# A transformer layer with linear attention and eight experts: one order of steps, one weight ring, and fourteen expert visits

## The edit

All of the kernel's work now stands in one list of steps, that every engine follows. Main tokens are normalized first; the prefix's follow between the first projections (px, pt), in bf16. The first three routed visits are merged step by step with the queries, attention (as, an, af) and the output projection; the other eleven with the shared expert, in proportion to a cost model of TensorE's time. There are 14 visits of fixed sizes, given greedily to the expert with most tokens left: the sum is 2,800 columns and 26 blocks. A visit that got no token has an index beyond the weights, and its gathers move nothing; TensorE still does its matmuls, on what its memory holds. All weights go through one ring of 11 pieces. Token numbers are scattered to DRAM instead of token rows, and the rows are gathered. The router's weights are the stationary operand (9 columns, the shared gate among them) and the tokens the moving one. Attention takes four heads of a chunk per step.

```diff
-VM = 384
-NFULL = 2 * NT // VM
...
-VSIZE = visit_sizes()
+VSIZE = [336, 336, 312, 296, 256, 256, 256, 256, 112, 104, 104, 80, 48, 48]
+VM = max(VSIZE)
...
+ABSENT = 64
+ORDER = [0, 1, 2, 3, 4, 5, 6, 7, 8, 9, 10, 11, 12, 13]
+EARLY = 3
...
+    main = []
+    turn = 0
+    for i in range(2 * H):
+        main.append(("q", i, 0))
...
+        if i >= 19:
+            main += attention_step(turn)
+            turn += 1
...
+    for fq in range(4):
+        main += [("wo", fq, ctg) for ctg in range(4)]
...
+    order = list(front)
+    visits = [("rx", ORDER[0], s) for s in range(VSUB[ORDER[0]])]
+    for k in range(EARLY):
+        visits += routed(k)
+    order += merge(main, visits)
...
+    visits = []
+    for k in range(EARLY, NV):
+        visits += routed(k)
+    order += merge(shared[:-9], visits)
...
+def attention_step(n):
+    steps = []
+    if n < 32:
+        steps.append(("as", n, 0))
+    if 1 <= n <= 32:
+        steps.append(("an", n - 1, 0))
+    if n >= 2:
+        steps.append(("af", n - 2, 0))
+    return steps
...
+def merge(one, two):
+    all_one, all_two = sum(map(cost, one)), sum(map(cost, two))
+    out, done_one, done_two, k = [], 0.0, 0.0, 0
+    for step in one:
+        out.append(step)
+        done_one += cost(step)
+        if step[0] == "wo" and step[2] < 3:
+            continue
+        while k < len(two) and done_two * all_one <= done_one * all_two:
+            out.append(two[k])
+            done_two += cost(two[k])
+            k += 1
+    return out + two[k:]
...
-                for ic in range(ICH):
-                    ins = t.matmul(PS[4][:, 0:NE], uslot(qc + 1, ic * 128, (ic + 1) * 128),
-                                   RT32[:, ic * NE:(ic + 1) * NE], start=(ic == 0), stop=(ic == ICH - 1))
+                for ic in range(ICH):
+                    ins = t.matmul(PS[4 + ct % 2][0:9, 0:128], RT32[:, ic * 9:(ic + 1) * 9],
+                                   xturn(ct, ic * 128, (ic + 1) * 128), start=(ic == 0), stop=(ic == ICH - 1))
...
+            def scores(n, i):
+                g, c = i // TCH, i % TCH
+                t.wait_ge(s_fin, 3 + g)
+                bank_free(t, n, 0)
+                t.matmul(PS[3][:, :], OAB[:, KM + g * NT + c * 128:KM + g * NT + c * 128 + 128], heads4(g, c),
+                         start=True, stop=True).then_inc(s_grp, 1)
...
+            def gather_piece(n, src, j, c, last, width=PIECE):
+                ring_free(n)
+                col = j * NIDX + c
+                g.indirect_dma_start(piece(n, width), None, src.ap(),
+                                     bass.IndirectOffsetOnAxis(ap=IDX[:, col:col + 1], axis=0),
+                                     bounds_check=last, oob_is_err=False).then_inc(s_piece[n % NRING], 16)
```

More of the change, by code:

```diff
@@ L24 @@
 ROPE_BASE = 10000.0
-N_PK, N_Q, N_K = 2 * KVH, 2 * H, 2 * KVH
-ROPE_LAG = 3
-VM = 384
-NFULL = 2 * NT // VM
[L37 to L48, removed]
@@ L51, with covers @@
-VSIZE = visit_sizes()
+VSIZE = [336, 336, 312, 296, 256, 256, 256, 256, 112, 104, 104, 80, 48, 48]
+VM = max(VSIZE)
 NV = len(VSIZE)
 VSUB = [(n + 127) // 128 for n in VSIZE]
+NBLK = sum(VSUB)
 VROW = [128 * sum(VSUB[:j]) for j in range(NV + 1)]
 NSLOT = VROW[NV]
+YROW = [sum(VSIZE[:j]) for j in range(NV + 1)]
+HP = 384
+def covers(sizes):
+    state = {c: [(c, 1)] for c in range(1, NE + 1)}
+    for s in reversed(sizes):
+        nxt = {}
+        for c, pairs in state.items():
+            for left, most in pairs:
+                nxt.setdefault(c, []).append((max(left + s, s + c), max(most, s + 1)))
+                taken = max(-(-left // c), most)
+                if c < NE and taken <= s:
+                    nxt.setdefault(c + 1, []).append((left + taken, max(most, taken)))
+        state = {}
+        for c, pairs in nxt.items():
+            best, kept = 1 << 30, []
+            for left, most in sorted(set(pairs)):
+                if most < best:
+                    kept.append((left, most))
+                    best = most
+            state[c] = kept
+    return min(left for pairs in state.values() for left, _ in pairs) > 2 * NT
@@ L56 @@
+assert covers(VSIZE)
 NU = SI // IFF
 PIECE = 2048
-THIRD = [(0, 4), (4, 8), (8, 11)]
 NRING = 11
-RATE = 0.325
-def make_schedule():
-    routed = [("rx", 0, s) for s in range(VSUB[0])]
-    for j in range(NV):
-        routed += [("rg", j, i) for i in range(IFCH)]
-        for ft in range(4):
-            routed.append(("rd", j, ft))
-            if j + 1 < NV and ft < VSUB[j + 1]:
-                routed.append(("rx", j + 1, ft))
+NGU, NDA = 2 * IFCH, 8
+NIDX = NGU + NDA + 4
+ABSENT = 64
+ORDER = [0, 1, 2, 3, 4, 5, 6, 7, 8, 9, 10, 11, 12, 13]
@@ new lines, with routed @@
+EARLY = 3
+def make_schedule():
+    front = []
+    halves = [("pt", i // 2, i % 2) for i in range(2 * TCH)]
+    items = [("mk", i, 0) for i in range(8)] + [("mv", i, 0) for i in range(TCH)]
+    front += [("px", 0, 0), ("px", 1, 0)]
+    for i, item in enumerate(items):
+        front.append(item)
+        if i == 0:
+            front.append(("t2", 0, 0))
+            front.append(("px", 2, 0))
+        if i == 4:
+            front += [("rk", 0, 0), ("gr", 0, 0)]
+        if i >= 4:
+            front.append(halves.pop(0))
+            if len(halves) % 2 == 0 and 8 - len(halves) // 2 + 2 < TCH:
+                front.append(("px", 8 - len(halves) // 2 + 2, 0))
+    while halves:
+        front.append(halves.pop(0))
+        if len(halves) % 2 == 0 and 8 - len(halves) // 2 + 2 < TCH:
+            front.append(("px", 8 - len(halves) // 2 + 2, 0))
+    for i in range(TCH):
+        front += [("pv", i, 0), ("ro", 0, i)]
+    front.append(("ex", 0, 0))
+    for i in range(8):
+        front.append(("pk", i, 0))
+        if i == 2:
+            front.append(("fx", 0, 0))
+        if i >= 3:
+            front.append(("ro", 1, i - 3))
+    front += [("ro", 1, i) for i in range(5, 8)] + [("ex", 1, 0)]
+    main = []
+    turn = 0
+    for i in range(2 * H):
+        main.append(("q", i, 0))
+        if i == 1:
+            main.append(("fx", 1, 0))
+        if i >= 1:
+            main.append(("ro", 2 + (i - 1) // 8, (i - 1) % 8))
+            if (i - 1) % 8 == 7:
+                main.append(("ex", 2 + (i - 1) // 8, 0))
+        if i >= 10 and (i - 10) % 8 == 0:
+            main.append(("fx", 2 + (i - 10) // 8, 0))
+        if 3 <= i <= 18:
+            k = i - 3
+            if k >= 1:
+                main.append(("sb", k - 1, 0))
+            if k <= 14:
+                main.append(("sa", k, 0))
+        if i >= 19:
+            main += attention_step(turn)
+            turn += 1
+    main += [("ro", 5, 7), ("ex", 5, 0)]
+    main += attention_step(turn)
+    turn += 1
+    main += attention_step(turn) + [("fx", 5, 0)]
+    turn += 1
+    while turn < 34:
+        main += attention_step(turn)
+        turn += 1
+    main.append(("xo", 0, 0))
+    for fq in range(4):
+        main += [("wo", fq, ctg) for ctg in range(4)]
+    def routed(k):
+        j = ORDER[k]
+        steps = [("rg", j, i) for i in range(IFCH)]
+        for ft in range(4):
+            steps.append(("rd", j, ft))
+            if k + 1 < NV and ft < VSUB[ORDER[k + 1]]:
+                steps.append(("rx", ORDER[k + 1], ft))
+        return steps
[4 more added lines that the diff above has]
+    order += merge(main, visits)
@@ L75, in make_schedule @@
         shared += [("sg", u, i) for i in range(IFCH)] + [("sd", u, ft) for ft in range(4)]
[L77 to L99, removed]
+    visits = []
+    for k in range(EARLY, NV):
+        visits += routed(k)
+    order += merge(shared[:-9], visits)
     ct = 0
-    while si < len(shared):
-        if shared[si] == ("sd", NU - 1, 0):
+    for step in shared[-9:]:
+        if step == ("sd", NU - 1, 0):
             order += [("cb", c, 0) for c in range(ct, TCH)]
             ct = TCH
-        order.append(shared[si])
-        si += 1
+        order.append(step)
         for _ in range(2):
@@ L119, with after @@
+STEP_PIECES = [pieces_of(step) for step in SCHED]
 PIECE0 = [sum(STEP_PIECES[:n]) for n in range(len(SCHED) + 1)]
-PIECE_READ = []
+def after(step):
+    return GROUP0[POS[step] + 1]
+FREED = []
 for _n, (_k, _a, _b) in enumerate(SCHED):
-    _g = GROUP0[_n]
-    if _k == "rg":
-        PIECE_READ += [_g + 1, _g + 2]
+    if _k == "mk" and _a % 2 == 0:
+        FREED.append(after(("pk", _a + 1, 0)))
+    elif _k == "mv" and _a == 0:
+        FREED += [after(("pv", TCH - 1, 0))] * 4
+    elif _k == "q" and _a % 2 == 0:
+        FREED.append(after(("q", _a + 1, 0)))
+    elif _k == "wo" and _b == 0:
+        FREED += [after(("wo", _a, 3))] * 4
+    elif _k == "rg":
+        FREED += [GROUP0[_n] + 1, GROUP0[_n] + 2]
@@ new lines, with bank_plan @@
+RBANK = [0, 1, 4]
+PAIRS = [[2, 3], [5, 6]]
+def bank_plan():
+    fills, plan, r, q = [0] * 8, [], 0, 0
+    for kind, a, b in SCHED:
+        if kind in ("mk", "mv", "pv", "pk"):
+            banks = [[2, 5, 6][a % 3]]
+        elif kind == "q":
```

(214 more changed lines are left out.)

1508 lines of the change are left out of this document (644 added, 864 removed).

## The computation

```python
def layer(x):
    xn = _layernorm(x, axis=-1)
    # linear attention: 16 heads, 4 kv heads, 128 wide, causal
    q, k, v = xn @ Wq.T, xn @ Wk.T, xn @ Wv.T           # split into heads
    q, k = rope(q), rope(k)
    qf, kf = elu(q) + 1, elu(k) + 1
    state, z = cumsum(kf[..., :, None] * v[..., None, :]), cumsum(kf)   # over tokens
    attn = (qf @ state / (qf @ z + EPS)) @ Wo.T
    # experts: 8 of inner width 1408, two per token; shared one of width 5632
    probs = softmax(xn @ router_w.T)
    top_w, top_i = top_k(probs, 2); top_w /= sum(top_w)
    expert_out[e] = (silu(xn @ w_gate[e]) * (xn @ w_up[e])) @ w_down[e]
    routed = sum(combine[e] * expert_out[e])
    shared = (silu(xn @ sw_gate) * (xn @ sw_up)) @ sw_down
    return x + attn + routed + sigmoid(xn @ shared_gate_w) * shared
```

## Baseline

| | before |
|---|---|
| time, median of 3 runs | 2968.37 us (2960.82 to 3034.93) |
| span of the profiled execution, slowest core | 2972.9 us |
| spans of the 8 cores in it | 2950.5 to 2972.9 us |
| TensorE matmul busy | 2405.8 us (81%), 13,508 matmuls |
| VectorE, ScalarE, GpSimd busy | 603.9, 404.4, 567.0 us |
| bytes that the DMA queues wrote | 442.62 MB, mean 149 GB/s |
| HBM read | 690.44 MB |
| chain of waits that ended last | PE 59%, DMA 27%, issue 5%, DVE 4% |

### Profiler output for the unedited kernel

The page is one execution under the profiler, slowest core; times in us unless marked ns, Lnnn a source line. Parts: engine busy times, 40 slices in busy tenths (PEclk is TensorE's granted clock), DMA queues, the critical chain, the costliest instruction groups (busy, mean ns, idle before and its releaser), DMA issues.

```text
span 2972.9 us, 36265 instructions; the slowest of 8 cores (2950.5 to 2972.9 us)
## 1 busy us (share of the span) xinstructions
PE 2405.8 (81%) x13508; PEld 1272.9 (43%) x13508; DVE 603.9 (20%) x1357; ACT 404.4 (14%) x795; POOL 567.0 (19%) x671
## 2 busy tenths in 40 slices
PE   4568878665879769798887979898988999898469
PEld 3453433333335435344453636454544544343124
DVE  3434445333111001010000101110102101111322
ACT  4422323222001010111101010001010000000000
POOL 0000120000113222222222222223222322222210
PEclk9659889676889889898998999999999999999789
DMA  9523364100449999999999999999999999998573
GB/s 310 169 46 68 80 169 78 29 1 1 90 100 174 185 182 173 192 170 185 179 181 180 176 185 156 175 169 180 171 172 170 157 173 168 170 165 167 173 167 119
DMA packets 130456, 442.62 MB, mean 149 GB/s; under 512 B 14704, under 2 KB 15216, under 8 KB 126064
## 3 DMA queue, kind: packets, MB, share of 16 engines
q0 software_dynamic: 96048, 347.75, 70.2%
q1 hardware_dynamic: 33088, 84.17, 8.5%
q10 hardware_dynamic: 1152, 8.39, 0.8%
HBM read 690.44 MB, written 68.16 MB: 255 GB/s over the span
## 4 chain that ended last, share of the span: by engine, by line
PE 59%; DMA 27%; issue 5%; DVE 4%; ACT 2%; DVEq 1%; POOL 1%; another core or an unknown queue 0%; ACTq 0%; SPq 0%; POOLq 0%
PE ps L609 17%; PE ps L626 10%; DMA y_slots<-YST 8%; PE ps L569 7%; PE ps L577 6%; DMA U<-sw_gate_up 4%; PE ps L590 4%; PE ps L378 3%; DMA U<-w_down_b,U 3%; DMA U<-sw_down_b 3%; DMA WA<-sw_gate_up 2%; PE ps L471 2%; PE ps L529 2%; PE ps L366 2%; PE ps L396 2%
## 5 line engine op out<-in xcount | busy, mean ns | idle before, releaser
L609 PE MATMUL ps<-XN,WA 128*128 128x512 bf16 x1344 | 305.3, 388 | 59.1 <-DMA WA<-sw_gate_up 56.1
L609 PE MATMUL ps<-XN,U 128*128 128x512 bf16 x1472 | 329.0, 384 | 25.2 <-DMA U<-sw_gate_up 24.6
L609 PEld LDWEIGHTS ps<-XN,U 128*128 128x128 bf16 x1472 | 144.5, 99 | 201.4 <-issue 35.0
L609 PEld LDWEIGHTS ps<-XN,WA 128*128 128x128 bf16 x1344 | 133.0, 100 | 223.0 <-issue 74.5
L1189 POOL DMA_INDIRECT WA<-w_gate_up,U x159 | 150.9, 949 | 348.0 <-PE ps L569 91.6
L929 DVE TENSOR_TENSOR A<-GSR,ps 128x384 bf16<-128x384 f32 (+8 forms) x143 | 60.8, 425 | 683.8 <-PE ps L577 613.5
L1189 POOL DMA_INDIRECT U<-w_gate_up,U x127 | 121.1, 954 | 410.3 <-PE ps L569 103.2
L569 PE MATMUL ps<-KV,WA 128*128 128x384 bf16 (+8 forms) x1264 | 158.6, 278 | 38.9 <-ACT YST L1102 37.6
L590 PE MATMUL ps<-WA,A 128*128 128x512 bf16 x738 | 176.7, 391 | 16.4 <-DMA WA<-w_down_b,U 7.9
L937 DVE TENSOR_TENSOR A<-GS,ps 128x512 bf16<-128x512 f32 x88 | 60.6, 688 | 628.2 <-PE ps L609 628.2
L590 PE MATMUL ps<-U,A 128*128 128x512 bf16 x582 | 147.0, 403 | 40.4 <-DMA U<-w_down_b,U 19.0
(11 more groups left out here) (195 smaller groups left out, 2412.1 us busy)
## 6 DMA issues: line engine op xcount, KB each, us to landing
y_slots<-YST SPq DMA_DIRECT2D x120, 256.0 KB
U<-sw_gate_up POOLq DMA_DIRECT2D x46, 512.0 KB
WA<-sw_gate_up POOLq DMA_DIRECT2D x42, 512.0 KB
x_slots<-YST SPq DMA_DIRECT2D x1, 15360.0 KB, 95.3
WA<-x_prefix ACTq DMA_DIRECT2D x8, 1024.0 KB, 10.0
OA<-x_main SPq DMA_DIRECT2D x8, 1024.0 KB, 25.7
WA<-wq_oc POOLq DMA_DIRECT2D x16, 512.0 KB, 7.2
WA<-sw_down_a POOLq DMA_DIRECT2D x16, 512.0 KB
```

The source lines that it names most:

```text
L609: ins = t.matmul(PS[PAIRS[k % 2][half]][:, :], piece(p + half)[:, ic * 128:(ic + 1) * 128], XN[:, ic * NT + tt * 512:ic * NT + tt * 512 + ...
```

## Timing with the edit

Faster: a run takes 15.7% less time than it did.

The changed kernel took 2506.47 us (median of 6 runs, 2501.45 to 2758.19) against 2968.52 us, a ratio of 0.843 (95% interval 0.8399 to 0.846): 466 us, or 15.7%, faster. The profiled execution spans 2501.2 us on its slowest core.

What follows compares the result with a forecast made beforehand. TensorE was taken to bound the kernel nearly everywhere, throttled by layernorm, attention, then weights and buffers. Busy 2165 us plus idle 270 gave 2435, plus 15 for new stalls: 2450 us, range 2370 to 2600.

Steps and rivals of the forecast that it cites:

- TensorE bounds the kernel, and shorter work shortens it: Whole kernel: TensorE bounds it nearly everywhere; busy time goes from 2406 to about 2195 us, and some 30 us less.
- 2,800 columns for 3,376: Routed visits: fewer token columns take away 98 us of TensorE's work; 26 blocks for 30 take away 42 us.
- The opening: Until 250 us, TensorE waiting on layernorm: the prefix leaves this part, so 107 us idle become 70.
- Attention's waits: From 250 to 950 us: fillers take most of TensorE's 167 us idle; 50 stay.
- DMA no longer the limit: Weight and row traffic: nine of 14 visits hold tokens, some 345 MB written instead of 443, 1960 us at 176 GB/s.
- Idle in the experts' part: From 950 to 2500 us, where weights and buffers throttle TensorE: of 198 us idle, 80 stay.
- The forecast's way to a slower kernel: Skipped gathers still occupy queues, no routed visit before 950 us: 365 MB after that, 3025 us; slower had chance 0.015.
- The end: Last part of the kernel: of 95 us idle, 70 stay.
- new stalls: Whole kernel: 15 us added to the sum for new stalls of the strict order of steps.

## Review

### Why the prediction was right, and where its terms missed

The forecast was 2450 us in 2370 to 2600, much faster; 2506 us was measured. Point by point:

- **TensorE bounds the kernel, and shorter work shortens it: right.** Its busy time was to fall from 2406 to 2165 us and fell to 2156. Gate and up matmuls went from about 574 (an estimate) to 463 us (476 forecast), the router from 55.7 to 29.6 us, the prefix transposes from 30.8 to 11.5 us. But 2,800 columns for 3,376 are worth less than their busy time (98 us were forecast, and 42 for the four blocks): with the sizes of before put back, busy time rose by 110 us and the kernel's time by about 75.
- **The opening (the first 250 us), 107 us idle, was to keep 70: 96 stayed.** The prefix left the opening, but its transposes, now placed between the first projections, wait there: 34.6 us for ScalarE's copies of the ones before, 20.9 us at once. The larger wait is the main tokens' own, whose transposes wait for VectorE to normalize them:

```profile
PE ps L548 <- DVE OA L824: 51.3, 7, 17.4
```

- **Attention's waits were to be filled by early visits (three of the experts' visits merged into this part), 50 us to stay: near in size, wrong in reason.** Of the 500 us after the opening 64 stayed idle. But with no early visit the output projection still ended 189 us earlier than before: idle time up to the shared expert was 145 us for 266, busy time 493 for 579. With the three visits it was 161 us, no less. What may have cut it is that scores of four heads come in one matmul one step ahead, that attention runs among the query projections, and that weights come through a long ring; these were not tried one by one. Early visits are worth 76 to 97 us, mostly through weight traffic that they move forward: on the dies that end first, TensorE waited for weights for 91 us between 885 and 2150 us without them and 41 with them.
- **DMA no longer the limit: right, and worth much.** Eight of 14 visits hold tokens on seven cores and nine on one (nine were forecast): 318.8 MB for 345. From 750 to 1750 us the DMA engines were still 0.96 busy, but TensorE was 97% busy beside them. With the weights of the six empty visits (104 MB) gathered again the kernel took 2722 us, 219 more. Skipping alone in the kernel before (five visits, 86 MB) gave only some 60 us, for there the visits with tokens came close together at full queues, and TensorE waited 84 us for copies of y.
- **Idle in the experts' part, 80 us to stay: the step that missed.** From 750 to 2250 us it was 106 us, 80 of them in the last 500, with the DMA engines 0.27 busy. The sum priced a skipped gather at nothing. With no gathers for the empty visits, and all matmuls as they are, the kernel took 2388 us: the skipped gathers cost 115 us, about 40 of them in TensorE's busy time, at a mean clock of 0.940 for 0.953, and the rest in idle time. Each still holds GpSimd 1.0 us and 0.27 us to the next, 204 of them 259 us, and puts its packets on the queues, while an 11-piece ring lets GpSimd run only 11 gathers ahead; which of these costs most is open. The forecast's way to a slower kernel did name skipped gathers that still occupy the queues, but at the price of all their bytes and with no early visit let through before 950 us (3025 us); the packets stayed, the bytes did not, and the early visits were done by 885 us. The Trainium skill ("Perfetto Trace Analysis", DMA Instruction — SWDGE (GPSIMD)) says that the profile's end of a gather issued by GpSimd is the end of descriptor generation and not of the data's movement; the trace agrees, 995 ns on average whether rows move or not.
- **The end, 95 us idle to become 70: 80 stayed.** GpSimd issues the loads of the last weights behind its gathers of y in one list, and each pair of gathers waits for VectorE's combination. The chain of waits of the changed kernel shows one of four such rounds (start, length):

```profile
2316.81 2.36 DVE OA L1096
2319.21 0.70 issue
2319.91 1.75 POOL VB L1323
...
2323.63 10.62 DMA RING<-sw_gate_up
2334.49 16.12 PE ps L741 x64
```

The change left this as it was: TensorE waited 70 us for it before and 73 after.

Idle time was forecast at 285 us (15 of them for new stalls) and measured at 345. Those 60 us, less 9 us of busy time, plus the 5 us by which the median lies above the profiled execution, are the 56 us by which the time missed.

**The main cause of the outcome** is twofold. The weights of the visits without tokens no longer fill the queues while TensorE waits: gathered again, they cost 219 of the 466 us. And the first part, reordered and with shorter work of its own, is over about 207 us earlier by the two traces (at 638 instead of 845 us, with no routed visit in it). The smaller visits are worth about 75 us and the early ones 76 to 97. These overlap, since all but the 207 were taken from the whole, so they sum to more than the 466 us; skipping alone in the old order gave some 60 us. What of the 207 us belongs to the opening, to attention and to the ring was read from waits and not tried one by one.

### What to carry to other kernels

Price a skipped transfer by its issue and its packets and not by its bytes: here 204 of them cost 115 us. Where a transfer-bound stage is mixed with a compute-bound one, look at the traffic of each stretch: 86 MB less were worth 60 us in one order, and 104 MB less 219 us in another. Ask of a filler what the stage does without it; here a better order inside the stage had done the work already.

### What the hardware showed

- A gather with all rows out of bounds costs GpSimd what a real one does (995 ns and a gap of 0.27 us) and leaves its packets in the queues, 128 of them small (without 204 such gathers the kernel had 29,380 fewer packets, 144 for each).
- Beside such gathers, matmuls of 48 to 112 columns stop again and again, mostly for 0.5 to 1.3 us, for nothing that the profile shows ("issue"), but on the cores of one die only: 33 to 42 us in the gate and up matmuls (L716) on cores 0 to 3, at most 0.5 us on cores 4 to 7. With no early visits it was the other die (45 to 69 us, and at most 0.8), and without the gathers no core had over 3.2 us in that group. With all weights gathered one die still had 9.5 to 16.7 us, so it isn't skipped gathers alone. Why one die, and which, is open. Some of the stops, of core 3 in the changed kernel:

```profile
1931.61 0.40 PE L716 MATMUL ps<-VB,RING 128*128 128x104 bf16 x5 [0.36 <-issue]
...
1933.88 0.21 PE L716 MATMUL ps<-VB,RING 128*128 128x104 bf16 x1 [0.55 <-issue]
1934.61 0.30 PE L716 MATMUL ps<-VB,RING 128*128 128x104 bf16 x3 [0.52 <-issue]
```

  The Trainium skill ("Runtime: NRT & Kernel Launch", Instruction fetch mechanics) says that a sequencer fetches its instructions through a DMA queue of its own, in blocks of 256, mostly hidden. A fetch held up by the gathers' packets would give about one stop per block; an estimate from this figure of the Trainium skill is 27 blocks for the 3,427 matmuls and as many weight loads from 1750 to 2250 us. The trace has 72 stops there in this group alone, with one to five matmuls between some of them, so late fetches of whole blocks don't explain them by themselves, and the cause is open.
- The page's HBM read was 723.14 MB with the weights skipped and with all of them gathered, and 515.52 MB without those gathers. It counts gathers as issued, or the skipped rows are read after all; these runs don't tell which.
- The granted clock was 1.00 where TensorE was 96 to 98% busy, 0.76 where it was 62% busy, from 2000 to 2250 us with all weights gathered, and 0.84 in the changed kernel's opening, at 61%.
